# Two output chunks in one PSUM bank and one residual operation, in an attention and feed-forward layer

## The edit

The products of chunks 2p and 2p+1 go to one PSUM bank (pairs alternate between the two banks), interleaved so that the bank's 512 columns have the order batch, chunk, token. DVE does nothing after an even chunk, and after an odd one it adds both, as one operation of 128x512. The counts of the semaphore `s_res` are halved accordingly. In DVE's order, the residuals at oo(0) and oo(2) are gone, and those at oo(1) and oo(3) cover two chunks. The matmuls have the same number and columns.

```diff
-    FA = 8 * GA
+    FA, RA = 8 * GA, 4 * GA
 def store_x1(i, u):
-                wait(sp, s_res, i, 16, 8 * (u + 1))
+                wait(sp, s_res, i, 8, 4 * (u + 1))
...
-                sp.wait_ge(s_res, FA - 4 + 4 * h)
+                sp.wait_ge(s_res, RA - 2 + 2 * h)
 def residual(i, u, ms):
                 for m in ms:
+                    if m % 2 == 0:
+                        continue
                     wait(dve, s_ft, i, 16, 8 * u + m + 1)
                     wait(dve, s_f, i, 16, 8 * u + m + 1)
-                    ring = chunk_view(2 * i + u, m)
-                    v.scalar_tensor_tensor(out=ring, in0=wops[m % 2][:, 0:2 * P].rearrange("p (b s) -> p b s", b=4),
-                                           scalar=1.0 / (SO * SW), in1=ring, op0=ALU.mult,
+                    ring = group_cols(2 * i + u).rearrange("p (b n) -> p b n", b=4)[:, :, (m - 1) * S:(m + 1) * S]
+                    two = wops[(m // 2) % 2][:, :].rearrange("p (b n) -> p b n", b=4)
+                    v.scalar_tensor_tensor(out=ring, in0=two, scalar=1.0 / (SO * SW), in1=ring, op0=ALU.mult,
                                            op1=ALU.add).then_inc(s_res, 1)
 def out_products(i, u, ms):
                 for m in ms:
-                    wait(pe, s_res, i, 16, 8 * u + m - 1)
+                    wait(pe, s_res, i, 8, 4 * u + m // 2 - 1)
                     c = slice(m * P, (m + 1) * P)
-                    three(wops[m % 2][:, 0:2 * P],
-                          [(wo_h[:, d, c], wo_l[:, d, c], oh[:, u, d, :], ol[:, u, d, :]) for d in range(2)]
+                    to = wops[(m // 2) % 2][:, :].rearrange("p (b m s) -> p b m s", b=4, m=2)[:, :, m % 2, :]
+                    three(to,
+                          [(wo_h[:, d, c], wo_l[:, d, c], *(o[:, u, d, :].rearrange("p (b s) -> p b s", b=4)
+                                                            for o in (oh, ol))) for d in range(2)]
                           ).then_inc(s_f, 1)
...
-            pe.wait_ge(s_res, FA)
+            pe.wait_ge(s_res, RA)
```

## The computation

```python
def attn(x):                       # Wc[cond]: 64x64, Wqkv: 1024x768, Wo: 256x1024
    z = einsum('bct,bcd->bdt', x, Wc[cond])
    q, k, v = split(z @ Wqkv + bqkv)
    return softmax(q @ k.T / sqrt(256)) @ v @ Wo + bo
x = x + attn(x)
# W2[cond]: 1024x1024; ffn: x W + b, plus a low-rank product whose rank is picked per token
x = x + ffn(einsum('bsi,boi->bso', x, W2[cond]))
```

## Where the time went without the edit

| | before |
|---|---|
| median of 3 executions | 2238.83 us (2238.68 to 2240.48) |
| profiled execution | 2238.85 us, its span 2237.2 us |
| PE busy | 2184.9 us (98%) |
| DVE busy | 1479.5 us (66%) |
| ACT busy | 1088.9 us (49%) |
| DVE busy from 400 to 800 us (attention stage) | 341.96 us |
| residual operations (L1070) between 200 and 700 us | 162, 419 ns each, 66.9 us |
| output products (L1366 to L1368, 128x256) between 200 and 700 us | 324 matmuls per line |

### Profiler output for the unedited kernel

One profiled execution on the slowest core, in us unless ns is written; L12 is line 12 of the kernel. 1 busy time (PEld: TensorE's weight loads), 2 busy tenths in 40 slices (PEclk: granted clock), 3 DMA queues, 4 the chain that ended last, 5 costly groups with the idle time before them and its releaser, 6 DMA issues.

```text
span 2237.2 us, 90288 instructions
## 1 busy us (share of the span) xinstructions
PE 2184.9 (98%) x35930; PEld 1946.6 (87%) x35930; DVE 1479.5 (66%) x3748; ACT 1088.9 (49%) x2770; POOL 61.2 (3%) x128
## 2 busy tenths in 40 slices
PE   7999999999999989999999999999999999999998
PEld 4666666666666669999999999999999999999998
DVE  7888888888888855555555555555555555555555
ACT  6777777777777753422332333234224323332332
POOL 4000000000000000000000000000000000000000
PEclk9999999999999999999999999999999999999999
DMA  8678787878778784313133233123313314331303
GB/s 294 243 267 302 266 299 280 294 276 294 269 273 290 263 313 189 116 41 134 59 115 115 73 121 115 47 70 115 115 59 134 115 40 153 115 115 59 115 22 115
DMA packets 137162, 374.19 MB, mean 167 GB/s; under 512 B 38464, under 2 KB 54976, under 8 KB 106944
## 3 DMA queue, kind: packets, MB, share of 16 engines
q1 hardware_dynamic: 126784, 297.68, 37.0%
q0 software_dynamic: 10112, 72.36, 8.7%
HBM read 228.43 MB, written 141.56 MB: 165 GB/s over the span
## 4 chain that ended last, share of the span: by engine, by line
PE 75%; SPq 8%; DMA 6%; DVE 5%; issue 4%; ACT 2%; DVEq 0%; ACTq 0%
PE bank L1519 21%; PE bank L1521 11%; PE bank L1564 9%; PE bank L1565 9%; PE bank L1566 9%; PE bank L1409 8%; DMA over<-wc_in 5%; SPq L386 2%; PE bank L1366 1%; PE bank L1534 1%; PE bank L1579 1%; PE bank L1580 1%; SPq L389 1%; PE bank L1368 1%; PE bank L1367 1%
## 5 line engine op out<-in xcount | busy, mean ns | idle before, releaser
L1519 PE MATMUL bank<-xs,w 128*128 128x128 f16 x8192 | 626.4, 219 | 2.3 <-DVE xs L1036 2.3
L1409 PE MATMUL bank<-w,xs 128*128 128x512 f16 (+1 forms) x3072 | 555.2, 328 | 2.2 <-DVE w L1049 2.1
L1519 PEld LDWEIGHTS bank<-xs,w 128*128 128x128 f16 x8192 | 476.7, 98 | 2.7 <-issue 2.5
L1409 PEld LDWEIGHTS bank<-w,xs 128*128 128x128 f16 x3072 | 290.7, 99 | 163.6 <-issue 3.0
L1521 PE MATMUL bank<-xs,w 128*128 128x64 f16 x8192 | 406.7, 193 | 0.1
L1564 PE MATMUL bank<-y,wf 128*128 128x128 f16 x2048 | 349.6, 220 | 2.0 <-ACT us L901 2.0
L874 ACT ACTIVATE over<-bank 128x256 f32<-128x256 f32 x256 | 95.9, 375 | 523.7 <-PE bank L1521 523.7
L1565 PE MATMUL bank<-y,wf 128*128 128x128 f16 x2048 | 349.5, 220 | 0.0
L1566 PE MATMUL bank<-y,wf 128*128 128x128 f16 x2048 | 349.5, 219 | 0.0
L1521 PEld LDWEIGHTS bank<-xs,w 128*128 128x128 f16 x8192 | 336.7, 98 | 0.3 <-issue 0.3
L876 ACT CAST y<-over 128x256 f16<-128x256 f32 x256 | 103.7, 405 | 283.1 <-DVE over L1224 283.1
(11 more groups left out here) (185 smaller groups left out, 4054.9 us busy)
## 6 DMA issues: line engine op xcount, KB each, us to landing
w<-ws POOLq DMA_DIRECT2D x68, 1024.0 KB, 6.6
stage<-w_in SPq DMA_DIRECT2D x64, 1024.0 KB, 8.1
ws<-wf SPq DMA_DIRECT2D x64, 1024.0 KB, 6.8
xr<-x_in SPq DMA_DIRECT2D x31, 1024.0 KB, 9.1
x<-xr SPq DMA_DIRECT2D x31, 1024.0 KB, 4.4
xr<-x SPq DMA_DIRECT2D x124, 256.0 KB, 3.8
out<-xr SPq DMA_DIRECT2D x124, 256.0 KB, 2.4
wk<-y SPq DMA_DIRECT2D x16, 448.0 KB, 5.5
```

What stands on the lines that cost most here:

```text
L1409: e = mm(zps[q % 2][h][:, 0:hi - lo], lhs, rhs[:, k, lo:hi], start=(k == 0 and lhs is a and rhs is wq_h), stop=(k == K - 1 and lhs is b))
L1519: mm(both, hi[:, k, c], x_k, start=(k == 0), stop=False)
```

## A guess before measuring

It took the attention stage's loop of mix load, two steps, last residual, store and SyncE's queue as binding: -0.33 - 0.1 + 0.27 = -0.16 us, times 32 is -5 us, partly absorbed. Predicted 2235 us, range 2225 to 2245.

## On the chip

New time over old: 1.0020, so close to no change.

The change made the kernel slower by a little: 2244.71 us, median of 20 runs (2240.99 to 2247.97), against 2240.37 us, median of 20 runs of the kernel before beside it (2236.44 to 2245.91). The ratio is 1.0020, with a 95% interval of 1.0013 to 1.0026.

A forecast was written before the change was run, and what follows sets the result against it.

The forecast's parts named there:

- the loop of mix load, step, last residual, store of x1 and SyncE's queue: Attention stage: claimed chain of waits from one mix load's landing to the next, 24.7 us, about two steps, some 32 times.
- the last residual before the store: End of the loop on VectorE: covering two chunks takes 692 ns against 0.42 us, so the store leaves 0.27 us later.
- TensorE's products and the feed-forward stage: Outside the loop's sum: TensorE's products stay the same and the feed-forward stage is not touched.
- The first term: Between late mix split and score reduction: the residual goes, so reduction and softmax start about 0.33 us earlier per loop.
- The estimate of 0.1 us per turn: On VectorE: each pair saves one start and two waits, taken as -0.1 us per loop.
- The way to the other side: Attention stage: 0.33 us hidden behind TensorE's products, 0.27 us kept on store and output split, 32 times: 2247 us.

## Looking back

### Why the prediction was wrong

Forecast was a gain of about 4 us, and the kernel lost 4.3 us (ratio 1.0020, 1.0013 to 1.0026). The time of 2244.71 us lies at the upper edge of the range of 2225 to 2245 us, on the wrong side.

**What was right.** That the loop of mix load, step, last residual, store of x1 and SyncE's queue bounds the attention stage, about 30 times: 0.27 us of idle VectorE work put ahead of the old residual costs 9.0 us (ratio 1.0043), and put behind it costs nothing in the whole time (0.9993). That the last residual before the store lasts 0.27 us longer: 0.68 against 0.41 us. That TensorE's products and the feed-forward stage are not touched: a 128x256 matmul takes 273 ns in both kernels, and 5.1 of the 5.8 us between the profiled spans are there when the feed-forward stage begins.

**The step that failed.** The forecast was a sum per turn of the loop: -0.33 us for the score reduction and the softmax, which were to start earlier once the residual ahead of them was gone, -0.1 us for saved starts and waits, +0.27 us for the longer last residual. The first term failed. The prediction let the score reduction, "and the softmax behind it", start 0.33 us earlier, and the softmax did not. In 18 of the 28 turns between the start and the end of the stage the reduction did start earlier, but the exponential stands behind two weight pieces on ScalarE: it started 1.45 us after the split of the mix matrix before and 1.36 us after it with the change, and 0.10 of the 0.33 us came through. In the other ten turns the reduction came to wait for TensorE's scores, and nothing came through (the exponential 1.86 to 1.98 us after the split before, 2.02 to 2.09 us after). With the exponential put one weight piece earlier the kernel gained nothing either (2246.38 us), since the piece then lay between it and the copy of the transposed probabilities on ScalarE. With the first pair of a step merged alone, the whole of this side of the change measured 0.9991 (0.9982 to 1.0000), at best 4 us.

**The estimate of 0.1 us per turn** for a saved start and two waits on VectorE did not show either. Without it these 18 turns come out: -0.10 + 0.27 = +0.17 us, and 0.16 us measured from the mix split to the store's issue (8.57 to 8.73 us). The other ten are 0.33 us longer (9.78 to 10.11 us), 0.27 us of which is the residual's; the rest was not followed up.

**The main cause of the loss** is therefore the second pair of a step: chunks 2 and 3 are added together, after the later of them, directly ahead of the store of x1 that holds up SyncE's queue. Merging that pair alone cost 8.2 us (2248.95 us, ratio 1.0042), merging the other pair alone cost nothing (2238.81 us). It is not the form: two 128x256 operations at the pair's place were no faster (2248.31 us). Most of the cost goes through the store, by the two kernels with idle work (9.6 us apart). In the part of the stage behind 441 us the low halves of o, q and k, which also stand behind the wide residual, have a share: there idle work behind the residual, which holds up only them, costs 3.2 us, and the change loses 4.0 us.

**The way to the other side** that the prediction named was nearly what happened: 0.33 us hidden, 0.27 us kept, 2247 us. It put the hiding on TensorE's products; that is so in ten of the turns, and in the other 18 it was ScalarE's queue, which left 0.10 us of it. ScalarE's timeline for that step would have shown it beforehand; only VectorE's was read, in which the next operation follows at once and looks free to move.

**What depends on the order of the queue.** With the mix loads and the first weight load ahead of the load of x, and the store of x1 moved to the end of SyncE's half, the queue no longer binds, both kernels get faster (2210.25 and 2215.47 us), and the wide residual still costs 5.2 us, this time by TensorE's waits for the low halves of q and k (6.8 us before, 13.9 us after). With the residual ahead of the split of z it costs 14.7 us by TensorE's waits for that split. A wide operation in that place was paid for on each path that came to bind. Moving the mix loads alone made a new wait, for weight loads of which one took 10.32 us to land (2278.51 us).

The Trainium skill says in "Perfetto Trace Analysis", section "Optimizing Scalar/DVE Operations", that larger operations help "if the engine is saturated", and that where VectorE is not saturated but causes bubbles on other engines, breaking instructions up may let work be done sooner. By that rule a merge may lose, and the trace agrees: VectorE is busy 334 of 400 us, the merge saves it 11.3 us over the kernel, and none of that is time.

What stays open: added up over the 28 turns, the differences from the mix split to the store's issue miss the measured times by up to 1.9 us (6.2 for 4.3 us in the change), and why the kernel with idle work behind the residual gains ahead of 441 us most of what it loses behind it was not followed up.

### What to carry to other kernels

Before two operations on one engine are merged, look at what waits for the first and what stands behind the last: the merged one ends with the later of them, and its whole extra length counts if a store or a queue hangs on it. Merge where the pair ends away from the binding chain, and keep the last piece before a store small. A gain ahead of a step that two engines share is real only if the other engine had been idle there: read that engine's timeline too. And in a queue that issues in order, a store that waits for compute belongs behind the loads that do not need it: the whole reordering was worth 1.3% here, of which 0.6% came with the first loads alone moved up.

### What the runs showed of the hardware

VectorE's operations overlap in the trace: the 128x256 residual is recorded with 0.42 us, but the next operation starts 0.33 us after it, and for 128x512 it is 0.68 us and 0.59 us (426.87 to 427.46 us). Two narrow ones take 0.07 us more than a wide one by the distance of starts; by the recorded lengths it would be 0.16 us. Merging saves less than the durations say.

A DMA's place in SyncE's queue counted for more than its length: with the mix loads and the first weight load ahead of the load of x, and the store's wait behind the second weight load, the same transfers gave 1.3% (2210.25 against 2240.73 us beside it). The Trainium skill says in "DMA: Bandwidth & Descriptors", section "Anatomy of one DMA — SWDGE (gpsimd) path", that a wait on a semaphore happens on the issuing sequencer before dispatch and not in the DMA engines. This agrees with the chain of SyncE's queue: in the change with the load of x moved back, the last residual ends at 418.64 us, the store's issue follows at 418.73 us, and the queue's next entries (L428, L413) only behind it.

The output of a matmul written in runs of 64 columns with gaps of 64, instead of 256 in a row, made no difference: 273 ns in both kernels, and one starts 0.11 us after the other in both.
